# Perceiver layer: differential self-attention projected and converted in two halves of the heads

### What does this kernel compute?

```python
def _L0_attn_ref(x, Wq, Wk1, Wk2, Wv, Wo, lambda_logit):   # x: (1, 256, 256), 16 heads of 16
    q, k1, k2, v = (_split_heads(x @ W.T) for W in (Wq, Wk1, Wk2, Wv))
    s1 = jnp.einsum('bhqd,bhkd->bhqk', q, k1) * SCALE
    s2 = jnp.einsum('bhqd,bhkd->bhqk', q, k2) * SCALE
    s1 = jnp.where(causal, s1, MIN_VAL)
    s2 = jnp.where(causal, s2, MIN_VAL)
    attn = softmax(s1) - sigmoid(lambda_logit) * softmax(s2)
    attn = attn / jnp.maximum(jnp.sum(jnp.abs(attn), -1, keepdims=True), 1e-6)
    out = jnp.einsum('bhqk,bhkd->bhqd', attn, v)
    return out.transpose(0, 2, 1, 3).reshape(B, T, D_MODEL) @ Wo.T

x = x + _L0_xattn_ref(_layernorm(x), ctx_1024, ...)
x = x + _L0_attn_ref(_layernorm(x), ...)
x = x + _L0_ffn_ref(_layernorm(x), ...)
```

### What was edited?

The projections of q, k1 and k2 and their conversions are made in two halves of 8 heads, with one semaphore count for each half. TensorE projects the first halves of q, k1, k2 and the second halves of q and k1, then makes the dots and masks of the first pair, and behind them the second half of k2 and the values. The second half of k2 is converted after ScalarE's first exponential and VectorE's maxima of the first pair; the values' copies come behind VectorE's first difference. Each set of pairs' banks is now one bank of each of S[0], S[1] and ACC. All eight roundings of w1 on ScalarE come ahead of the norm's copy; those of w2 come between the first conversions, those of sw1 behind the conversion of k1's second half. sw1 and sw2 get semaphores of their own.

```diff
--- before.py
+++ after.py
@@ -289,7 +289,7 @@
 
         x_in, wq_in, wkv_in, wo_in = sem("x_in"), sem("wq_in"), sem("wkv_in"), sem("wo_in")
         ctx_in = [sem("ctx_in0"), sem("ctx_in1")]
-        lam_in_done, small_in, aw_in, w1_in, w2_in, sw_in = sem("lam_in_done"), sem("small_in"), sem("aw_in"), sem("w1_in"), sem("w2_in"), sem("sw_in")
+        lam_in_done, small_in, aw_in, w1_in, w2_in, sw_in = sem("lam_in_done"), sem("small_in"), sem("aw_in"), sem("w1_in"), sem("w2_in"), [sem("sw1_in"), sem("sw2_in")]
         out_done = sem("out_done")
 
         pool_const, const_ready = sem("pool_const"), sem("const_ready")
@@ -320,7 +320,7 @@
         SMALL = 8
 
 
-        A_BANKS = ((S[0][:, 0], S[0][:, 1], S[1][:, 0]), (S[1][:, 1], ACC[:, 0], ACC[:, 1]))
+        A_BANKS = tuple((S[0][:, i], S[1][:, i], ACC[:, i]) for i in range(2))
 
         def a_scores(h, t):
 
@@ -364,9 +364,9 @@
             sp.wait_ge(pv_done, TILES)
             sp.dma_start(w2_sb[:], w2.rearrange("(n p) d -> p n d", p=P)).then_inc(w2_in, 16)
             sp.wait_ge(sum_psum, KV)
-            sp.dma_start(sw1_sb[:], sw1.rearrange("(c p) n -> p c n", p=P)).then_inc(sw_in, 16)
+            sp.dma_start(sw1_sb[:], sw1.rearrange("(c p) n -> p c n", p=P)).then_inc(sw_in[0], 16)
             sp.wait_ge(y_psum, 1)
-            sp.dma_start(sw2_sb[:], sw2.rearrange("(n p) d -> p n d", p=P)).then_inc(sw_in, 16)
+            sp.dma_start(sw2_sb[:], sw2.rearrange("(n p) d -> p n d", p=P)).then_inc(sw_in[1], 16)
             sp.wait_ge(res_ready, 1)
             sp.dma_start(out.rearrange("(t p) d -> p t d", p=P), xn[:]).then_inc(out_done, 16)
             sp.wait_ge(out_done, 16)
@@ -616,24 +616,37 @@
                 copy(hi[:, cols], src[:, cols]).then_inc(w1_hi, 1)
 
             act.wait_ge(w1_in, 16)
-            for k in range(EARLY_SPLITS):
+            for k in range(W1_CHUNKS):
                 split_high(w1_sb, w1h, k)
             norm_copy(1)
-            for k in range(EARLY_SPLITS, W1_CHUNKS):
-                split_high(w1_sb, w1h, k)
-            act.wait_ge(aq_psum, 1)
-            copy(aqh[:], S[0].rearrange("p u q -> p (u q)"), ASCALE).then_inc(aq_ready, 1)
+
+            def q_part(hf):
+
+                cols = slice(hf * 512, hf * 512 + 512)
+                act.wait_ge(aq_psum, 3 * hf + 1)
+                copy(aqh[:, cols], S[0][:, hf, :], ASCALE).then_inc(aq_ready, 1)
+
+            def k_part(hf, b):
+
+                cols = slice(hf * 512, hf * 512 + 512)
+                act.wait_ge(aq_psum, 3 * hf + b + 2)
+                nc.scalar.activation(aks[:, b, cols], (S[1], ACC)[b][:, hf, :], ACT.Identity, scale=signs[:, 0:1]).then_inc(aq_ready, 1)
+
             act.wait_ge(small_in, 16 * SMALL)
-            for b, src in enumerate((S[1], ACC)):
-                act.wait_ge(aq_psum, b + 2)
-                nc.scalar.activation(aks[:, b, :], src.rearrange("p u q -> p (u q)"), ACT.Identity, scale=signs[:, 0:1]).then_inc(aq_ready, 1)
-                if b == 0:
-                    act.wait_ge(sw_in, 32)
-                    for k in range(SW1_CHUNKS):
-                        split_high(sw1_sb.rearrange("p c n -> p (c n)"), sw1h, k)
+            q_part(0)
             act.wait_ge(w2_in, 16)
-            for p in range(WR):
+            for p in range(WR // 2):
                 w2_high(p)
+            k_part(0, 0)
+            for p in range(WR // 2, WR):
+                w2_high(p)
+            k_part(0, 1)
+            q_part(1)
+            k_part(1, 0)
+            act.wait_ge(sw_in[0], 16)
+            for k in range(SW1_CHUNKS):
+                split_high(sw1_sb.rearrange("p c n -> p (c n)"), sw1h, k)
+
             def a_exps(h, t):
 
                 ex = (ex0, ex1)[t][:, h // 2 % 2, h % 2]
@@ -657,6 +670,8 @@
                         act.wait_ge(a_ready, 4 * (k - 1))
                     act.wait_ge(amax_ready, 3 * k + 1)
                     a_exps(2 * k + 1, 1)
+                if k == 0:
+                    k_part(1, 1)
                 if k >= 2:
                     aT_copy(2 * k - 3)
                 if k < AH // 2:
@@ -886,16 +901,31 @@
             residual(1)
             layer_norm(1)
 
-            dve.wait_ge(aq_ready, 1)
-            nc.vector.scalar_tensor_tensor(aql[:], S[0].rearrange("p u q -> p (u q)"), ASCALE, aqh[:].bitcast(F32), ALU.mult, ALU.subtract).then_inc(ak_ready, 1)
-            for b, src in enumerate((S[1], ACC)):
-                dve.wait_ge(aq_ready, b + 2)
-                nc.vector.scalar_tensor_tensor(aks[:, b, :], src.rearrange("p u q -> p (u q)"), signs[:, 1:2], aks[:, b, :].bitcast(F32), ALU.mult, ALU.add).then_inc(ak_ready, 1)
-            dve.wait_ge(aq_psum, 4)
-            dve.wait_ge(vs_zero, 1)
-            for k in range(2):
-                nc.vector.tensor_copy(vs.rearrange("p t (j k) d -> p (t j) k d", k=2)[:, :, k, AD * k:AD * k + AD],
-                                      MX[:, 1, :].rearrange("p (n k d) -> p n k d", k=2, d=AD)[:, :, k, :]).then_inc(ak_ready, 1)
+            def q_part(hf):
+
+                cols = slice(hf * 512, hf * 512 + 512)
+                dve.wait_ge(aq_ready, 3 * hf + 1)
+                nc.vector.scalar_tensor_tensor(aql[:, cols], S[0][:, hf, :], ASCALE, aqh[:, cols].bitcast(F32), ALU.mult, ALU.subtract).then_inc(ak_ready, 1)
+
+            def k_part(hf, b):
+
+                cols = slice(hf * 512, hf * 512 + 512)
+                dve.wait_ge(aq_ready, 3 * hf + b + 2)
+                nc.vector.scalar_tensor_tensor(aks[:, b, cols], (S[1], ACC)[b][:, hf, :], signs[:, 1:2], aks[:, b, cols].bitcast(F32), ALU.mult, ALU.add).then_inc(ak_ready, 1)
+
+            def v_part():
+
+                dve.wait_ge(aq_psum, 7)
+                dve.wait_ge(vs_zero, 1)
+                for k in range(2):
+                    nc.vector.tensor_copy(vs.rearrange("p t (j k) d -> p (t j) k d", k=2)[:, :, k, AD * k:AD * k + AD],
+                                          MX[:, 1, :].rearrange("p (n k d) -> p n k d", k=2, d=AD)[:, :, k, :]).then_inc(ak_ready, 1)
+
+            q_part(0)
+            k_part(0, 0)
+            k_part(0, 1)
+            q_part(1)
+            k_part(1, 0)
 
             def maxima(k):
 
@@ -925,8 +955,12 @@
             for k in range(AH // 2 + 1):
                 if k < AH // 2:
                     maxima(k)
+                if k == 0:
+                    k_part(1, 1)
                 if k:
                     difference(k - 1)
+                if k == 1:
+                    v_part()
             dve.wait_ge(vstep, steps[0])
 
             step(nc.vector.scalar_tensor_tensor(den[:], esum[:, :, 0, :], DENOM_MIN, absum[:], ALU.mult, ALU.max))
@@ -1203,22 +1237,35 @@
             idle(S[1][:, 0], 4)
             pe.wait_ge(xnT_ready, CT * 2)
             pe.wait_ge(aw_in, 16 * 5)
+
+            def projected(dst, w, hf):
+
+                for n in range(2 * hf, 2 * hf + 2):
+                    for c in range(CT):
+                        last = mm(dst[:, hf, n % 2 * TOK:n % 2 * TOK + TOK], w[:, c, n * P:n * P + P], xnT[:, c, :], start=(c == 0), stop=(c == CT - 1))
+                last.then_inc(aq_psum, 1)
+
+            def projected_values():
+
+                for t in range(TT):
+                    for c in range(CT):
+                        last = mm(MX[:, 1, t * D:t * D + D], xnT[:, c, t * P:t * P + P], awv_sb[:, c, :], start=(c == 0), stop=(c == CT - 1))
+                last.then_inc(aq_psum, 1)
+
+
             for dst, w in ((S[0], awq_sb), (S[1], awk1_sb), (ACC, awk2_sb)):
-                for n in range(AG):
-                    for c in range(CT):
-                        last = mm(dst[:, n // 2, n % 2 * TOK:n % 2 * TOK + TOK], w[:, c, n * P:n * P + P], xnT[:, c, :], start=(c == 0), stop=(c == CT - 1))
-                last.then_inc(aq_psum, 1)
-            for t in range(TT):
-                for c in range(CT):
-                    last = mm(MX[:, 1, t * D:t * D + D], xnT[:, c, t * P:t * P + P], awv_sb[:, c, :], start=(c == 0), stop=(c == CT - 1))
-            last.then_inc(aq_psum, 1)
-            pe.wait_ge(ak_ready, 3)
+                projected(dst, w, 0)
+            for dst, w in ((S[0], awq_sb), (S[1], awk1_sb)):
+                projected(dst, w, 1)
+
             def a_dots(k):
 
 
 
 
                 n, r = divmod(2 * k, SLOTS)
+                if k < 2:
+                    pe.wait_ge(ak_ready, 3 * (k + 1))
                 if k >= 2:
                     pe.wait_ge(aexp_ready, 8 * (k - 1))
                 for e, t, part, start in ((0, 0, aqh, True), (1, 1, aqh, True), (0, 0, aql, False), (0, 1, aqh, True), (1, 1, aql, False), (1, 0, aqh, False), (0, 1, aql, False), (1, 0, aql, False)):
@@ -1251,7 +1298,7 @@
 
                 pe.wait_ge(aT_ready, 4 * (q + 1))
                 if q == 0:
-                    pe.wait_ge(ak_ready, 5)
+                    pe.wait_ge(ak_ready, 8)
                 for e in range(2):
                     for t in range(TT):
                         for i in (4 * q + e, 4 * q + 2 + e):
```

(5 more changed lines are left out.)

### Where does the old version spend its time?

How to read it: one execution, slowest core, us unless ns; L and a number is a source line. 1 busy time by engine, 2 the same in 40 slices (tenths; PEclk the granted TensorE clock), 3 DMA queues, 4 the chain that set the end, 5 groups by cost and what they waited for, 6 DMA issues and landing times.

```text
span 533.9 us, 7185 instructions
## 1 busy us (share of the span) xinstructions
PE 505.8 (95%) x2579; PEld 331.7 (62%) x2579; DVE 360.1 (67%) x579; ACT 290.7 (54%) x493; POOL 325.8 (61%) x216
## 2 busy tenths in 40 slices
PE   4999989999999999999999999999997886999997
PEld 3778765645555556555465555655575543799996
DVE  3388884977767878857978742424535997537886
ACT  2867734533557745467756363534547885234452
POOL 2423535776878998979999979667769100203441
PEclk9999999999999999999999999999998578999999
DMA  6222003000000000000000461000291000000000
GB/s 216 80 79 80 1 1 95 1 0 2 0 2 0 2 0 0 1 0 2 1 1 1 158 249 66 0 0 2 77 363 33 0 2 2 0 1 1 2 2 20
DMA packets 11643, 20.60 MB, mean 39 GB/s; under 512 B 1110, under 2 KB 7896, under 8 KB 11224
## 3 DMA queue, kind: packets, MB, share of 16 engines
q1 hardware_dynamic: 11608, 20.15, 11.0%
HBM read 19.88 MB, written 0.26 MB: 38 GB/s over the span
## 4 chain that ended last, share of the span: by engine, by line
PE 83%; DVE 7%; DMA 4%; ACT 3%; SPq 2%; issue 1%; POOL 0%; DVEq 0%; ACTq 0%
PE ACC L1140 22%; PE S L1129 12%; PE S L1130 11%; PE MX L1034 6%; PE ACC L1348 5%; PE S L1304 5%; PE S L1071 4%; PE MX L1048 4%; PE S L1083 4%; DMA sw_sb<-sw_dram 2%; PE S L1004 2%; SPq L367 1%; DVE mpart L754 1%; PE MX L1260 1%; DMA wq_sb<-wq_dram 1%
## 5 line engine op out<-in xcount | busy, mean ns | idle before, releaser
L421 POOL TENSOR_TENSOR sum_p<-sum_p,probs 128x512 f32<-128x512 f32 (+1 forms) x123 | 219.9, 1788 | 48.2 <-ACT probs L568 34.5
L568 ACT ACTIVATE probs<-S 128x1024 f32<-128x1024 f32 x128 | 129.6, 1025 | 124.5 <-PE S L1130 119.8
L1140 PE MATMUL ACC<-probs,V 128*64 128x512 f32 x512 | 120.2, 601 | 0.0
L760 DVE TENSOR_REDUCE mpart<-MX 128x1 f32<-128x512 f32 x126 | 86.8, 691 | 31.3 <-PE MX L1034 30.3
L1129 PE MATMUL S<-Q,K 128*128 128x512 f32 x256 | 106.6, 417 | 0.5 <-ACT probs L568 0.4
L1130 PE MATMUL S<-Q,K 65*128 65x512 f32 x256 | 101.3, 396 | 0.0
L754 DVE TENSOR_REDUCE mpart<-MX 128x2 f32<-128x1024 f32 x49 | 59.9, 1222 | 19.1 <-PE MX L1048 16.9
L1129 PEld LDWEIGHTS S<-Q,K 128*128 128x128 f32 x256 | 48.5, 189 | 38.7 <-issue 25.2
L1140 PEld LDWEIGHTS ACC<-probs,V 128*64 128x64 f32 x512 | 32.6, 136 | 58.6 <-issue 51.8
L806 DVE TENSOR_TENSOR ACC<-ACC,probs 128x512 f32<-128x512 f32 x65 | 45.0, 693 | 31.4 <-ACT probs L568 31.2
L1130 PEld LDWEIGHTS S<-Q,K 65*128 65x128 f32 x256 | 48.4, 189 | 9.2
(11 more groups left out here) (211 smaller groups left out, 904.3 us busy)
## 6 DMA issues: line engine op xcount, KB each, us to landing
w_sb<-w_dram SPq DMA_DIRECT2D x2, 4096.0 KB, 13.7
raw<-ctxT_dram SPq DMA_DIRECT2D x8, 512.0 KB, 3.7
sw_sb<-sw_dram SPq DMA_DIRECT2D x2, 1024.0 KB, 14.8
wq_sb<-wq_dram SPq DMA_DIRECT2D x1, 1024.0 KB, 6.6
wo_sb<-wo_dram SPq DMA_DIRECT2D x1, 1024.0 KB, 5.0
awk_sb<-awk_dram SPq DMA_DIRECT2D x2, 512.0 KB, 5.0
awq_sb<-awq_dram SPq DMA_DIRECT2D x1, 512.0 KB, 3.6
xs<-x_dram SPq DMA_DIRECT2D x1, 256.0 KB, 2.8
```

The lines of the kernel that those rows point to most:

```text
L421: nc.gpsimd.tensor_tensor(total[:, cols], total[:, cols], probs[:, T % RING, cols], op=ALU.add).then_inc(psum_added, 1)
L568: nc.scalar.activation(probs[:, T % RING], S[T % 2].rearrange("p u q -> p (u q)"), ACT.Exp, scale=XSCALE).then_inc(probs_ready, 1)
L760: nc.vector.tensor_reduce(mpart[:, c, u:u + 1], MX[:, i % 2, :], AX.X, ALU.max).then_inc(mx_reduced, 1)
L1140: last = mm(ACC[HD * b:HD * b + HD, 0, :], V[:, t, g * HD:g * HD + HD], probs[:, T % RING, b * 512:b * 512 + 512], start=(t == 0), stop=(t ...
```

### How fast was the old version?

| | before |
|---|---|
| median of 3 runs | 535.53 us (535.02 to 536.11) |
| the profiled execution | 535.67 us, span 533.9 us |
| busy over the span: PE, DVE, ACT, POOL | 95%, 67%, 54%, 61% |
| the chain that ended last, by engine | PE 83%, DVE 7%, DMA 4%, ACT 3%, SP's queue 2% |
| first self-attention projection starts | 393.87 us |
| first dots of the pairs start | 407.98 us |

### What was predicted before the run?

The prediction took VectorE to set the pace in the pairs, so the first difference's start counts. Its terms, 1.5 - 0.7 + 0.6 = 1.4 us gained, gave 534.1 us, with a range of 532.3 to 536.0 us.

### Faster or slower?

The kernel needs nearly the same time, 0.33% less.

The kernel after takes 534.58 us (median, 533.21 to 536.75) against 536.34 us before (534.57 to 540.10), 22 runs each. The ratio is 0.9967, 95% interval [0.9955, 0.9979]: faster by 1.8 us, between 1.1 and 2.4 us. The profiled execution took 534.13 us, span 532.3 us.

A forecast was written before the change was run, and what follows sets the result against it.

The forecast's parts named there:

- the gain up to the first difference: Second pair's dots near 408.5 us instead of 409.6 us, their maxima at full clock ending near 412 us: 1.5 us gained.
- GpSimd's part: At VectorE's first difference, GpSimd's roundings two microseconds earlier disturb it less: 0.6 us gained.
- The first dots follow the fifth half: Before the first pair: five halves of 1.86 us from 393.87 us end near 403.1 us, first dots 4.9 us earlier.
- The values' copies behind the first difference: On VectorE, copies of 0.74 us that sat ahead of the pairs now follow the first difference: 0.7 us given back.
- VectorE sets the pace from there on: In the head pairs, VectorE is busy 4.48 of 5.00 us in 410 to 415 us; its first difference's start counts.
- The way to the other side: Clock 0.50 already at first dots: last half and values 3.75 us longer, about 537.5 us; chance of slower by over 0.2%: 0.13.

### Why was the prediction nearly right in its sum, and wrong in two of its terms?

The forecast was 534.1 us, 1.4 us faster than the 535.53 us known then; the kernel became 1.8 us faster (ratio 0.9967, 95% interval [0.9955, 0.9979]). The main cause is the halves: with them the first pair's dots begin 8.83 us after the first self-attention projection instead of 14.11 us, and VectorE's first difference of the two softmaxes at 16.96 us instead of 19.57 us. With the new order of the roundings alone, and the projections whole, the first difference came at 18.55 us and the ratio was 0.9988 [0.9977, 0.9998]; with the halves and five w1 roundings put back behind the norm it came at 17.05 us, with a ratio of 0.9973 [0.9962, 0.9985]. So the order alone gives 1.02 us of the 2.61 us at the first difference, and the rest comes with the halves. That the forecast's sum came out is in part luck: the gain up to the first difference was 1.1 us larger than forecast, GpSimd's part 1.0 us smaller, and the two errors cancelled. Point by point:

- **The first dots follow the fifth half, 4.9 us earlier: right.** They came 14.11 - 8.83 = 5.28 us earlier. That the wait for the shared weights and two roundings of them had held them back was right too, but worth little: with that wait and those roundings out of the way and no halves they moved by 0.96 us.
- **Most of that goes into the projections still to be made, and 1.5 us reach the first difference: the mechanism was right, the size too small.** The second pair's dots began 13.84 us after the first projection instead of 15.75 us (forecast: 1.1 us sooner, measured: 1.91 us), and the first difference began 2.61 us sooner. Most of the miss is work that was counted too long: the five halves up to the first dots took 8.83 us, not 9.2 us, and the first pair's dots and masks, the last half and the values 5.01 us, not 5.4 us. The clock gave 0.70 us, where the forecast had left 0.4 us for it. Before, the second pair's maxima began 2.02 us after its dots (409.62 to 411.64 us, at a granted clock of 0.50); after, 1.32 us (407.05 to 408.37 us, at 1.00), with no stop of TensorE ahead of them.
- **The values' copies behind the first difference give 0.7 us back: right on VectorE's own row** (0.66 us on the chain). Put ahead of the second pair's maxima, into a wait for TensorE, they made the third pair's maxima come 0.65 us sooner; in the times nothing can be told from it (ratio 0.9965 [0.9953, 0.9978]).
- **GpSimd two microseconds earlier disturbs the first difference less, 0.6 us gained: wrong, and with the other sign.** GpSimd's remainders of w2 did start 1.99 us earlier against the first projection, but the first difference moved 2.61 us, more than they did, and so met more of them. From its reciprocal to the end of its sums it took 4.57 us (410.17 to 414.74 us) instead of 4.16 us (413.44 to 417.60 us): 0.4 us lost. With those remainders held back until the first difference's products were done, the same work took 3.06 us (411.06 to 414.12 us in that run), and the ratio was 0.9950 [0.9931, 0.9969], an interval that overlaps that of the kernel after.
- **VectorE sets the pace from there on: right up to the fifth pair, wrong behind it.** The lead at the third pair's maxima was 1.55 us (2.61 - 0.66 - 0.41 = 1.54), close to the forecast's 1.4 us, and still 1.55 us at the fifth pair's (31.68 us against 33.23 us), but 1.17 us at the sixth pair's (36.99 us against 38.16 us), which waited 0.41 us for TensorE, and 0.98 us at the last difference. In the second half of the pairs the chain runs over ScalarE's exponentials and over turns, outputs and dots on TensorE, as the chain of the kernel before did from 432.8 us on. There sixteen output products took 2.68 us at a granted clock of 0.53; the last sixteen took 1.50 us at 1.00. With the values' copies ahead, a lead 0.65 us larger at the third pair was 0.07 us at the last difference, but in an execution whose clock in 435 to 450 us was 0.50, where that of the kernel after had 0.66, 1.00 and 0.66.
- **The way to the other side, a clock that falls already at the first dots: it did not happen.** The granted clock stayed at 1.00 until 408 us, 6 us behind the first dots.

That VectorE slows down beside GpSimd fits what the Trainium skill says in "SBUF — State Buffer", section "Who interferes with whom": a VectorE instruction with two SBUF inputs contends with a GpSimd instruction that reads SBUF, and whichever of the two starts first holds the shared ports for its whole length. This case's traces agree on the first part: a product with two inputs in SBUF took 0.94 us at most in the kernel after, and 0.48 us at most with GpSimd held back, while maxima that read PSUM took 0.69 us at most in either case. Which of the two held the ports, no run here shows.

What stays open: the times gained 1.8 us, and the profiled pair 0.94 us from the first projection on. The granted clock over the whole span differed between executions, from 0.964 to 0.976 in 20 runs of the kernel before and from 0.973 to 0.977 in 22 runs of the kernel after, so one execution of each does not give the mean; how far the change itself moves the clock in the later pairs wasn't separated. Nor does that figure sort the times: ten runs of the kernel after at 0.976 had a median of 533.9 us, eight at 0.977 one of 535.3 us. The halves with the old order of all the roundings were not run, so the share of each in the times stays rough. Whether the lead would last at full clock in those pairs wasn't tried.

### What carries over to other kernels?

Where a stage hands over whole tensors from engine to engine, cutting it in halves can move the first consumer by microseconds, but the gain is read at the engine that sets the pace afterwards: here 5.28 us at the first dots were 2.61 us at the first difference, 1.55 us at the third pair's maxima and 0.98 us at the last difference. When such a stage moves, look again at what an idle-looking engine does in the place where it arrives: GpSimd's background work cost the first difference 1.5 us, and one wait that moved this work behind it gave those 1.5 us back at the third pair's maxima; the ratio went from 0.9967 [0.9955, 0.9979] to 0.9950 [0.9931, 0.9969], in intervals that overlap. And where places late in a kernel are compared between executions, look first at the clock that each was granted there. With the values' copies put ahead, a lead of 1.15 us at the seventh pair's maxima was 0.08 us at the eighth's, in an execution that had 0.50 there against 0.66 and 1.00. Ask also whether the new order leaves TensorE without stops ahead of the next short products, since the clock that they get is part of their price.

### What did the runs show of the hardware that was not expected?

- GpSimd's subtractions on data in SBUF, of 0.74 us each in the median, stretch VectorE's products with two inputs in SBUF. The four of the first difference took 1.41 us alone. They took 1.83 us before, 2.30 us after, 2.78 us with the new order alone and 3.24 us with the halves and five w1 roundings behind the norm, as GpSimd's six subtractions (4.2 to 4.6 us together) covered 0.6, 1.4, 2.2 and all 3.2 us of them.
- With fewer stops on TensorE ahead of the pairs the granted clock fell later (0.91 instead of 0.67 in 408 to 412 us), but it fell: 0.50 in 412 to 416 us in both kernels.
- The later pairs met different granted clocks in executions of closely related kernels: in 440 to 445 us, 0.99 or 1.00 in three of the six that were profiled and 0.50 in the three others. Whether the kernel or the execution decides it, no run here shows.
